# Router logits of the last block taken from attention's own products, with the scatters and row copies around them rearranged

## The edit

The logits of the last block are (x + projection) centred and times the gate weights. They are now built from two products. One is made from the normalised rows that attention already has transposed (GATE: four matmuls into bank 4 just after K, scaled back with the deviation). The other comes with the output projection: `w_out` times the centred gate weights is folded into 16 more columns of `wout_sb` at the start of the kernel. The logistic becomes an Exp on ScalarE and an add and a reciprocal on VectorE, so no table changes. The XT, XC, LOGIT and SIG pieces go. Seven of a turn's ten scatters stand before MASK 1; the ids of the next row pair are written between the two scatters of a pair. The routing takes 23 instead of 16 steps of the second class ahead of the last UN. ScalarE makes 23 of the 32 row pairs in attention and the last nine between expert tiles (before: 28 and four).

```diff
-        PE_TURN = [..., (0, COUNT, 0), ..., (-2, COUNT, 1), (-2, T, 8), (-3, XT, 0), ..., (-3, LOGIT, 0), ...
-                   (-1, MAX, 0), (-2, TR, 0), (1, K, 0), (-2, TR, 1), (-2, PR, 0), (-2, PR, 1), ...
+        PE_TURN = [..., (0, COUNT, 0), (-2, COUNT, 1), ...
+                   (-1, MAX, 0), (-2, TR, 0), (1, K, 0), (1, GATE, 0), (-2, TR, 1), (-2, PR, 0), (-2, PR, 1), ...
-        ACT_TURN = [..., (10, ROW_L, 0), ..., (9, XC, 0), ..., (9, LC, 0), ..., (9, SIG, 0), ...
+        ACT_TURN = [..., (9, ODDS, 0), ..., (13, GATE, 0), (10, ROW_L, 4)]
-        POOL_TURN = [(8, FETCH, 2), (3, MASK, 10), (4, SCATTER, 0), (3, MASK, 11), (4, SCATTER, 1), (8, FETCH, 3), (7, ROOT, 0), (9, FETCH, 0),
-                     (4, SCATTER, 2), (4, MASK, 1), (3, ROOT_L, 0), (4, MASK, 2), (4, SCATTER, 3), (4, SCATTER, 4), (4, MASK, 4), (4, SCATTER, 5),
-                     (4, MASK, 5), (9, FETCH, 1), (4, SCATTER, 6), (4, SCATTER, 7), (4, MASK, 7), (4, SCATTER, 8), (4, MASK, 8), (4, SCATTER, 9)]
+        POOL_TURN = [(8, FETCH, 2), (3, MASK, 10), (3, MASK, 11), (8, FETCH, 3), (7, ROOT, 0), (9, FETCH, 0), (4, SCATTER, 0), (4, SCATTER, 1),
+                     (4, SCATTER, 2), (4, SCATTER, 3), (4, SCATTER, 4), (4, SCATTER, 5), (4, SCATTER, 6), (4, MASK, 1), (4, MASK, 2),
+                     (3, ROOT_L, 0), (4, SCATTER, 7), (4, MASK, 4), (4, MASK, 5), (9, FETCH, 1), (4, SCATTER, 8), (4, MASK, 7), (4, MASK, 8),
+                     (4, SCATTER, 9)]
...
+                elif kind == GATE:                       # on TensorE
+                    pe.wait_ge(at["anT_ready"], b + 1)
+                    for u in range(2):
+                        for c in range(HC):
+                            last = nc.tensor.matmul(bank[4][:, u * E:(u + 1) * E], anT[:, c, u * P:(u + 1) * P], gwT_centred[:, c, :],
+                                                    start=(c == 0), stop=(c == HC - 1))
+                    last.then_inc(l["gate_done"], 1)
...
+                    if n == 1:                           # SCORE on TensorE
+                        pe.wait_ge(l["gated"], min(b + 2, B))
...
-                        last = nc.tensor.matmul(bank[n][:, 0:H], attT[:, n, c, :], wout_sb[:, c, :], start=(c == 0), stop=(c == HC - 1))
+                        last = nc.tensor.matmul(bank[n][:, 0:H + E], attT[:, n, c, :], wout_sb[:, c, :], start=(c == 0), stop=(c == HC - 1))
...
-        ROWS_AT = {(B - 1, 0): 1, (B - 1, 1): 1, (B - 1, 2): 5, (B - 1, 3): 4, (B - 1, 4): 4}   # and one at each other ROW_L from (12, 2) on
+        ROWS_AT = {... one at each ROW_L from (12, 1) on, two at (13, 3) and (14, 3), (15, 3): 4, (15, 4): 3}
...
+                if kind == GATE:                         # on ScalarE
+                    act.wait_ge(at["deviation_ready"], b + 1)
+                    act.wait_ge(l["gate_done"], b + 1)
+                    for u in range(2):
+                        t = 2 * b + u
+                        last = nc.scalar.activation(prob[:, t, :], bank[4][:, u * E:(u + 1) * E], ACT.Identity, scale=mean[:, t:t + 1])
+                    last.then_inc(l["gated"], 1)
...
-            dve.wait_ge(l["prob_ready"], a + 1)
+            dve.wait_ge(l["logits_ready"], CUT[a + 1] // 2)
             ranked = prob[:, ts, :]
+            yield from chain(dve, nc.vector.tensor_scalar(ranked, ranked, 1.0, None, ALU.add))
+            yield from chain(dve, nc.vector.reciprocal(ranked, ranked))
...
-        ROUTE_FROM, BEFORE_LAST = CUT[1] // 2 + 1, 16
+        ROUTE_FROM, BEFORE_LAST = (CUT[1] // 2, 5), 23
...
+                dve.wait_ge(l["gated"], b + 1)           # PR on VectorE
+                nc.vector.tensor_tensor(prob[:, t, :], bank[n][:, H:H + E], prob[:, t, :], ALU.add)
                 nc.vector.tensor_tensor(x_sb[:, t, :], bank[n][:, 0:H], x_sb[:, t, :], ALU.add).then_inc(at["x_done"], 1)
...
-            batch_logits(pe, B - 1)
             transpose_in(0)
...
+            pe.wait_ge(s["prob_ready"], 2)               # first block: the folded columns
+            for c in range(HC):
+                for h in range(HC):
+                    last = nc.tensor.transpose(bank[6][:, (c * HC + h) * P:(c * HC + h + 1) * P], wout_sb[:, c, h * P:(h + 1) * P], ident[:, :])
+            last.then_inc(gate_made, 1)
+            pe.wait_ge(gate_ready, 2)
+            for c in range(HC):
+                for h in range(HC):
+                    last = nc.tensor.matmul(bank[6][:, c * E:(c + 1) * E], woutT[:, (c * HC + h) * P:(c * HC + h + 1) * P], gwT_centred[:, h, :],
+                                            start=(h == 0), stop=(h == HC - 1))
+            last.then_inc(gate_made, 1)
```

More of the change, by code:

```diff
@@ L177, in macaron_block @@
         wv = sb("wv", [P, HC, H])
-        wout_sb = sb("wout_sb", [P, HC, H])
+        wout_sb = sb("wout_sb", [P, HC, H + E])
         ident_b = sb("ident_b", [P, P], BF16)
@@ L220, in macaron_block @@
         gw_centred = mix[0:E, 0, :]
+        woutT = left[:, 0, :]
         xl = [spare[:, r * W:(r + 1) * W] for r in range(PLACES_X)]
@@ L226, in macaron_block @@
         ids, idx = part_u, source
-        small = sb("small", [P, 11, E])
-        mixed_at, mixed_end, to_rest, threshold, start, ahead_of, spread, left_over, extra, from_mixed, from_rest = \
-            [small[:, k, :] for k in range(11)]
+        small = sb("small", [P, 9, E])
+        mixed_at, mixed_end, to_rest, threshold, start, ahead_of, spread, from_mixed, from_rest = [small[:, k, :] for k in range(9)]
+        left_over, extra = [tile_u[:, k * E // TOPK:(k + 1) * E // TOPK, :].rearrange("p t k -> p (t k)").bitcast(F32) for k in range(2)]
         upto, full = [base[:, a, :] for a in range(2)], [jump[:, a, :] for a in range(2)]
@@ L278, in macaron_block @@
         gw_ready = sem("gw_ready")
-        gwT_made = sem("gwT_made")
-        gwT_ready = sem("gwT_ready")
+        gate_made = sem("gate_made")
+        gate_ready = sem("gate_ready")
         halves_ready = sem("halves_ready")
@@ L289, in macaron_block @@
                        "xeT_ready", "gu_done", "silu_ready", "hid_ready", "weights_ready", "down_done", "ye_ready", "stats_done")
-        last_names = ("agg_ready", "root_step", "root_ready", "xn_transposed", "xnT_ready", "logits_done",
-                      "logits_ready", "prob_ready", "picks_ready", "counts_done", "counts_ready", "seg_step", "seg_ready", "slots_ready", "passed_ready",
+        last_names = ("agg_ready", "root_step", "root_ready", "gate_done", "gated",
+                      "logits_ready", "picks_ready", "counts_done", "counts_ready", "seg_step", "seg_ready", "slots_ready", "passed_ready",
                       "passed_transposed", "eid_ready", "row_ready", "ids_ready", "xe_transposed", "xeT_ready", "gu_done", "silu_ready",
@@ L294, in macaron_block @@
         at = {n: sem(f"{n}_at") for n in (
-            "ones_set", "wqk_ready", "moment_ready", "var_ready", "rstd_ready", "mixed", "gathered0", "gathered1",
+            "ones_set", "wqk_ready", "moment_ready", "var_ready", "rstd_ready", "deviation_ready", "mixed", "gathered0", "gathered1",
             "gathered2", "gathered3", "an_ready", "an_transposed", "anT_ready", "qk_done", "hi_ready", "left_ready",
@@ L375, in macaron_block @@
         SCORE, MAX, T, MASK, PV, UN, TR, PR = "score", "max", "scoreT", "mask", "pv", "untranspose", "transpose", "project"
-        STATS, AGG, ROOT_L, ROW_L, XT, XC, LOGIT, LC, SIG = "stats", "agg", "root l", "row l", "xt", "xc", "logit", "lc", "sig"
+        STATS, AGG, ROOT_L, ROW_L, GATE, ODDS = "stats", "agg", "root l", "row l", "gate", "odds"
         COUNT, PASSED, CC, ROUTE, SCATTER = "count", "passed", "cc", "route", "scatter"
-        PE_TURN = [(-1, SCORE, 3), (-2, PASSED, 0), (-2, T, 5), (-2, T, 6), (-1, SCORE, 4), (-2, PV, 0), (-1, SCORE, 5), (0, COUNT, 0),
-                   (-2, T, 7), (-2, COUNT, 1), (-2, T, 8), (-3, XT, 0), (-1, SCORE, 6), (-2, T, 9), (-1, SCORE, 7), (-2, PV, 1),
-                   (-2, T, 10), (-2, T, 11), (-1, SCORE, 8), (-3, LOGIT, 0), (-1, SCORE, 9), (-2, PV, 2), (0, V, 0), (-2, PV, 3),
+        PE_TURN = [(-1, SCORE, 3), (-2, PASSED, 0), (-2, T, 5), (-2, T, 6), (-1, SCORE, 4), (-2, PV, 0), (-1, SCORE, 5),
+                   (-2, T, 7), (-2, T, 8), (-1, SCORE, 6), (-2, T, 9), (0, COUNT, 0), (-2, COUNT, 1), (-1, SCORE, 7), (-2, PV, 1),
+                   (-2, T, 10), (-2, T, 11), (-1, SCORE, 8), (-1, SCORE, 9), (-2, PV, 2), (0, V, 0), (-2, PV, 3),
@@ L382, in macaron_block @@
                    (-1, SCORE, 10), (1, NORM, 0), (-1, SCORE, 11), (-2, UN, 0), (-2, UN, 1), (1, Q, 0), (-1, MAX, 0), (-2, TR, 0), (1, K, 0),
-                   (-2, TR, 1), (-2, PR, 0), (-2, PR, 1), (0, SCORE, 0), (-1, T, 0), (0, SCORE, 1), (-1, T, 1),
+                   (1, GATE, 0), (-2, TR, 1), (-2, PR, 0), (-2, PR, 1), (0, SCORE, 0), (-1, T, 0), (0, SCORE, 1), (-1, T, 1),
                    (-1, T, 2), (-1, T, 3), (0, SCORE, 2), (-1, T, 4)]
[L385 to L388, removed]
```

(90 more changed lines are left out.)

13 lines of the change are left out of this document (removed).

## What the kernel has to compute

```python
def ffn(h):                                   # h: layer norm of x, 4096 x 256
    p = sigmoid(h @ gate_w.T)                 # 16 experts
    p = p / sum(p)
    w, idx = top_k(p, 2)
    w = w / sum(w)
    gate, up = split(h @ gate_up_proj[e])     # each expert e: 256 -> 2 x 128
    y = (silu(gate) * up) @ down_proj[e]      # 128 -> 256
    return sum over the two experts of w * y

x = x + 0.5 * ffn(layernorm(x))
x = x + attention(layernorm(x), w_qkv, w_out) # softmax(q k / 4, causal) v, then @ w_out
x = x + 0.5 * ffn(layernorm(x))
```

## The kernel as it stood

| | before |
|---|---|
| median of 3 runs | 790.62 us |
| the profiled execution: its time, its span | 790.76 us, 789.0 us |
| PE busy | 662.5 us (84%) |
| DVE busy | 522.2 us (66%) |
| ACT busy | 428.7 us (54%) |
| POOL busy | 409.8 us (52%) |
| chain that ended last, by engine | PE 55%; DVE 18%; POOL 10%; issue 6%; ACT 5%; DMA 4% |
| granted TensorE clock, window 300 to 400 us | 1.00 |
| granted TensorE clock, windows 560 to 600 and 600 to 640 us | 0.74, 0.66 |

### One profiled run, no edit

One profiled execution on the slowest core, in us unless ns is written; L12 is line 12 of the kernel. 1 busy time (PEld: TensorE's weight loads), 2 busy tenths in 40 slices (PEclk: granted clock), 3 DMA queues, 4 the chain that ended last, 5 costly groups with the idle time before them and its releaser, 6 DMA issues.

```text
span 789.0 us, 17401 instructions
## 1 busy us (share of the span) xinstructions
PE 662.5 (84%) x5435; PEld 531.3 (67%) x5436; DVE 522.2 (66%) x1606; ACT 428.7 (54%) x1014; POOL 409.8 (52%) x541
## 2 busy tenths in 40 slices
PE   2728999998779999999999989898767688999990
PEld 1517999997547667677766667566444477899980
DVE  7888644444677877877787777965437563444687
ACT  1634666775226565555456644466347666566750
POOL 5224566674625545443455432345375677777770
PEclk9959999999899999999999999999876679999995
DMA  7793455668654433334434333234511434766899
GB/s 252 242 324 106 133 174 174 180 188 141 171 137 133 110 106 100 98 102 123 111 102 114 95 89 101 61 99 121 170 63 36 152 125 152 217 192 195 300 339 312
DMA packets 96920, 121.04 MB, mean 153 GB/s; under 512 B 12352, under 2 KB 83280, under 8 KB 96848
## 3 DMA queue, kind: packets, MB, share of 16 engines
q1 hardware_dynamic: 82992, 81.82, 34.2%
q0 software_dynamic: 13824, 38.29, 16.8%
q10 hardware_dynamic: 32, 0.02, 0.0%
HBM read 51.99 MB, written 38.34 MB: 114 GB/s over the span
## 4 chain that ended last, share of the span: by engine, by line
PE 55%; DVE 18%; POOL 10%; issue 6%; ACT 5%; DMA 4%; SPq 1%; DVEq 0%; POOLq 0%; ACTq 0%
PE bank L1531 7%; PE bank L1219 7%; PE bank L620 6%; PE bank L679 6%; POOL grouped L460 5%; DVE mx L1037 4%; PE bank L1538 3%; PE bank L1231 3%; PE bank L699 3%; PE bank L627 3%; PE bank L640 3%; DVE stats L1711 3%; POOL pr L516 2%; PE bank L665 2%; PE bank L1522 2%
## 5 line engine op out<-in xcount | busy, mean ns | idle before, releaser
L1037 DVE TENSOR_REDUCE mx<-bank 128x2 f32<-128x512 f32 (+1 forms) x192 | 129.1, 685 | 49.5 <-PE bank L643 48.0
L516 POOL TENSOR_SCALAR_AFFINE_SELECT pr<-pr 128x512 f32<-128x512 f32 x128 | 80.9, 649 | 148.1 <-ACT pr L809 147.6
L809 ACT ACTIVATE pr<-bank 128x512 f32<-128x512 f32 x192 | 106.0, 609 | 46.8 <-PE bank L679 23.0
L1371 POOL DMA_INDIRECT spare<-normed,source x80 | 77.0, 962 | 73.1 <-PE bank L1522 40.2
L1219 PE MATMUL bank<-xeT,shared 128*128 128x128 f32 x640 | 87.5, 281 | 4.6 <-ACT xeT L1273 4.6
L1186 POOL DMA_INDIRECT returned<-shared,source x80 | 77.7, 971 | 25.6 <-issue 17.1
L1531 PE MATMUL bank<-xeT,shared 128*128 128x128 f32 x640 | 85.4, 277 | 0.1
L1219 PEld LDWEIGHTS bank<-xeT,shared 128*128 128x128 f32 x640 | 80.6, 198 | 5.1 <-issue 5.0
L1531 PEld LDWEIGHTS bank<-xeT,shared 128*128 128x128 f32 x640 | 78.6, 194 | 0.5 <-issue 0.5
L679 PE MATMUL bank<-pr,v_sb 128*32 128x256 f32 (+1 forms) x1024 | 59.0, 351 | 18.6 <-POOL pr L516 18.1
L431 POOL DMA_INDIRECT gathered_rows<-grouped,slot x64 | 65.0, 1016 | 14.3 <-issue 14.1
(11 more groups left out here) (340 smaller groups left out, 1482.2 us busy)
## 6 DMA issues: line engine op xcount, KB each, us to landing
shared<-parts SPq DMA_DIRECT2D x154, 128.0 KB
grouped<-pr SPq DMA_DIRECT2D x80, 132.0 KB
spare<-grouped SPq DMA_DIRECT2D x80, 132.0 KB, 2.3
spare<-parts SPq DMA_DIRECT2D x70, 128.0 KB
shared<-returned SPq DMA_DIRECT2D x32, 256.0 KB, 5.2
normed<-shared SPq DMA_DIRECT2D x8, 512.0 KB, 3.3
wgu_sb<-_L_ffn_gate_up_proj_dram SPq DMA_DIRECT2D x8, 512.0 KB, 9.0
wd_sb<-in_L_ffn_down_proj_dram SPq DMA_DIRECT2D x8, 512.0 KB, 7.5
```

The costliest lines, as they stand in the source:

```text
L516: nc.gpsimd.affine_select(out=m, in_=m, compare_op=ALU.is_ge, fill=0.0, base=0, pattern=[[0, 4], [1, P]], channel_multiplier=-1).then_inc( ...
L809: nc.scalar.activation(dst.rearrange("p h n -> p (h n)"), bank[n % 3][:, :], ACT.Exp).then_inc(at["exp_ready"], 1)
L1037: nc.vector.tensor_reduce(mx[:, u, h0:h0 + nh], bank[3 + n % 2][:, :].rearrange("p (h k) -> p h k", h=nh), AX.X, ALU.max).then_inc(at["max ...
L1371: nc.gpsimd.indirect_dma_start(xe[r], None, normed, bass.IndirectOffsetOnAxis(source[:, j:j + 1], 0)).then_inc(xe_loaded[r], 16)
```

## A guess before measuring

The prediction took TensorE as the limit of a steady turn (21.67 us busy of 22.88). Its terms, 10 us (steady turns) + 7 us (last three) + 5 us (end), summed to 22 us less, giving 768 us, range 754 to 783.

## Measured

Change in run time: -3.6%.

The changed kernel takes 761.36 us (median of 8 runs, 758.1 to 763.3) against 789.42 us for the kernel before in the same job (8 runs): 28.1 us less, ratio 0.9637, 95% interval 0.9612 to 0.9662. The profiled execution took 760.75 us with a span of 759.0 us.

What follows compares the result with a forecast made beforehand.

Steps and rivals of the forecast that it cites:

- 10 us from steady turns: Steady attention turns: about 0.85 us less a turn over some 12 turns, 10 us in all.
- 7 us from the last three turns: Last three attention turns: five of ten scatters moved ahead of the masks save 2.5 us a turn, 7 us in all.
- 5 us from the end: End of attention: second-class slots come about 6 us sooner, but the tile loop also follows TensorE, so 5 us counted.
- 0.85 us a turn: Steady turn on TensorE: about 0.45 (transposes) + 0.5 (wait for the copy) - 0.1 (wider projection).
- The prediction's 0.5 us for that wait: Steady turn: TensorE's wait for the copy ahead of the small logit matmuls goes; the copy takes 0.49 us.
- the logit matmuls were to stay at 1.07 us: Steady turn on TensorE: logit matmuls keep their 1.07 us but read normalised rows that are there anyway.
- TensorE and the exponentials then limit it: Last three turns: moving five scatters takes about 6 us from a turn's masks, but TensorE and ScalarE's exponentials limit gain to 2.5.
- the slots of the second class: End: GpSimd waits 3.12 us for them; seven more steps ahead of VectorE's last attention work bring them about 6 us sooner.
- The second reason: End: fewer rows and no logit copy stand in ScalarE's way, helping the slots come about 6 us sooner.
- The folding of the gate weights into the projection: Kernel start: folding the weights costs under 2 us and hides in the first routing.
- The strongest way to the other side: Scatters hold masks 3 us a turn, new waits tie TensorE to ScalarE, late rows slow tiles: 795 us; chance of slower 0.04.
- The seven scatters ahead of the first mask: Last three turns, opposing case: they need 7 x 1.3 = 9 us, wait for ScalarE's late rows, hold masks 3 us a turn.

## Looking back

### Why the prediction was right, and which of its reasons were not

The prediction gave 768 us, 754 to 783, as the sum of 10 us from steady turns, 7 us from the last three turns and 5 us from the end. The time is 761.4 us, 28.1 us less than before. Below, a turn is one pass for one batch of two token tiles, counted 1 to 15; each begins with ScalarE's copy of the batch's maxima. Turns 13 to 15 hold the scatters, and "the end" is the stretch from the last such copy (the 16th) to the first gate-up matmul of the last block.

**The main cause of the outcome is the order of GpSimd's list.** With nothing but the new list the kernel before went from 792.3 to 775.7 us, 16.6 us of the 28. Two things are in it. Seven instead of three of a turn's ten scatters now stand ahead of the masks 1 to 8, and none between the masks 10 and 11: with the scatters back among the masks the changed kernel took 775.7 instead of 761.4 us, and the last three turns 82.97 instead of 71.00 us. And the last block's root moved behind the second mask: with the root back between the masks the kernel took 766.2 us and a steady turn 0.64 us more. The rest, about 11.5 us as the difference of the two, comes with the other parts; in turns 1 to 9, where it is chiefly the new logit path, it is 7.0 us (197.42 us with the new list alone, 190.44 us with everything).

**The steady turn: right in mechanism, short in size.** The prediction put TensorE as the bound and 0.85 us a turn for the transposes, the wait for the copy and the wider projection. The turn shrank by 1.80 us, from 22.88 to 21.08. Of that, 0.64 us is the root's place in GpSimd's list, which the prediction left out, and about 1.15 us is the logit path (22.24 us with the new list alone, against 21.08). That TensorE is the bound, and that a piece costs the turn just what the chain shows, was borne out twice. The transposes alone put back cost 0.44 us a turn. With the copy and the matmuls added to them the turn grew by 2.1 us, so the copy and the matmuls account for 1.67 us of it: 1.07 us are matmuls, and the wait for the copy is the remaining 0.6 us. The prediction's 0.5 us for that wait was sound. Two terms of the sum were missing. The waits of TensorE in a turn before were two, 0.6 us behind ScalarE's copy and 0.6 us behind a mask on GpSimd, and only the first was counted. And the logit matmuls were to stay at 1.07 us, but the new ones took 0.80 us. The 10 us for all steady turns came near the measured 13.3 us (turns 1 to 12) in part by luck: too little for a turn, but times 12, while only the eight turns 2 to 9 shrank by about this much; turn 1 grew by 1.5 us, and turns 10 to 12 lost 1.2 us together.

**The last three turns: right place, 7 us predicted, 11.8 us measured.** The step that failed is "TensorE and the exponentials then limit it": of about 6 us moved out of a turn's masks only 2.5 us were counted as gain. TensorE had waited 9.9 us for masks in turns 14 and 15 together, and waits 2.7 us after the change, so little stood in the way. The other term that the sum lacked is TensorE's clock. In these two turns it was granted 0.94 and 0.73 of full speed before and 1.00 and 0.87 after. With only GpSimd's list exchanged in the kernel before, TensorE was busy there for 39.05 instead of 43.90 us with the same matmuls (367 and 366 records), at 1.00 and 0.87; and with the scatters back among the masks of the changed kernel it was busy for 41.37 instead of 36.12 us (350 records in both), at 0.82 and 0.83. So about half of what the order of the scatters is worth in these two turns, 4.85 of 10.52 us and 5.25 of 10.36 us, is the same matmuls running faster, and the rest is TensorE standing idle for less time. What makes the clock fall was not tested: in turn 15 TensorE stood idle for 9.35 us before the change and for 9.60 us after it, at clocks of 0.73 and 0.87.

The page "Perfetto Trace Analysis" of the Trainium skill (section "Tensor Engine Instruction (MATMUL, LD_WEIGHTS)") says that GpSimd works strictly in the order of its list. The trace agrees: a scatter of 0.98 us in front of a mask of 0.63 us delays the mask, even though the same engine had idled 9.74 us shortly before.

**The end: near in size (5 us predicted, 6.0 us measured), wrong in one of its two reasons.** The prediction credited the slots of the second class, which were to come about 6 us sooner: by seven more routing steps ahead of the last division, and by fewer rows and no logit copy on ScalarE. The first of the scatters that wait for these slots did come 5.1 us sooner, 24.07 instead of 29.12 us after the last copy. But the steps were not what did it. Of the seven, two are the add and the reciprocal of the new logistic; and with the other five taken back (18 instead of 23) that scatter came after 23.62 us, and the kernel took 760.6 us, no more than the changed one. (Part of the 23.62 us is chance: the projection right behind the last copy took 2.10 us there and 3.79 us in the changed kernel. The changed kernel with the old logit path put back as unused work, with all 23 steps and a projection of 2.10 us, had the scatter after 22.44 us, but began the division after 22.2 us, where the one with 18 steps began after 20.4 us.) With 23 steps the chain runs through VectorE's routing and only then through the division and the projection. The second reason fits the trace of the kernel before, whose chain at the end passes through ScalarE's rows, the copy and the logit matmuls of the last batch but one, and, behind six scatters, the root of the last batch:

```profile
612.19 0.48 ACT act_rows L746
612.71 1.89 PE bank L564 x8
...
631.34 0.75 POOL rstd L448
```

The copy and the matmuls are gone from there after the change. So are two of the six scatters in front of the last root, a part of the change that the prediction did not name: with four of them the root waits for attention (1.99 us) and no longer for scatters. The new GpSimd list on the kernel before brought 2.2 of the 6.0 us (37.86 against 40.03 us), though taking the scatter order back from the changed kernel cost only 0.6 us (34.65 us). No run took the rows, the copy, the matmuls and the two scatters away one by one, so their shares are argued, not shown. The load of the sigmoid's table, 1.28 us before the change, is gone too, but it was no part of that chain: ScalarE idled for 4.15 us behind it and the copy that followed.

The page "ScalarE: Activation LUTs" of the Trainium skill (section "What ACT_TABLE_LOAD costs") gives about 1,283 ns for such a load; the trace before agrees with 1.28 us. The drain of about 1,380 ns that the page adds to each switch does not show there: a load starts at 236.45 us and the exponential behind it at 237.75 us.

**The set-up hid as predicted, as far as the traces can tell, but the first turn grew.** The folding of the gate weights into the projection was expected to cost under 2 us and to vanish in the first routing. The first gate-up of the first block came at 60.9 to 61.7 us in the six traces of kernels with the folding, and at 61.0 and 62.4 us in the two without; the first copy of the maxima at 235.2 to 236.5 us with it, and at 233.7 and 237.5 us without. So its cost lies within the spread. The first turn took 20.56 or 20.57 us in every kernel with the new path and 19.05 or 19.06 us in the two without. That is not the folding: ScalarE waits there for the new gate matmuls before it scales their result, and what it does next comes late. In the changed kernel,

```profile
237.96 0.44 ACT L747 ACTIVATE prob<-bank,mean 128x16 f32<-128x16 f32 x2 [1.94 <-PE bank L589]
...
240.70 3.05 ACT L790 ACTIVATE pr<-bank 128x512 f32<-128x512 f32 x6
```

the first exponential starts 5.52 us after the copy of the maxima, and before the change it did so after 4.02 us: the 1.5 us of the turn.

**The strongest way to the other side did not come about, except for that 1.5 us.** It had named the new waits between TensorE and ScalarE, and they cost 1.5 us in turn 1 and nothing that shows in a steady turn, where TensorE waits for nothing. The seven scatters ahead of the first mask do wait for late rows (2.44 us and 1.45 us in two of the turns), but the hole was deep enough: 6.26 us of idle time were still left before the first mask of turn 15. The nine row pairs made between expert tiles did not show either: from the first gate-up to the end it took 153.7 us, 154.1 us before.

**Why the parts do not add up to the total.** Work put back in steady turns showed fully in turns 2 to 9 and in part not in the total, since turns 10 to 15 gave some back: 3.1 us in turns 1 to 9 in the case of the transposes became 1.1 us. Those turns wait for VectorE's routing, for the transfer of the maxima and for masks, and their granted clock went either way (0.87 and 1.00 in turn 10 for nearly the same work). What decides the clock there stays open.

### What to carry to other kernels

An engine that is 52% busy can still hold up the one that is 84% busy, if its list has slack work right in front of what the other waits for: look for the engine's longest idle stretch and see whether the slack work can stand there. List all waits of the bounding engine in one steady turn, and not only the wait that the change is about; here two of 0.6 us stood side by side, and one swap of two entries removed the second. When a wait goes, compare the bounding engine's busy time for the same instructions as well: here about half of the gain of the reordered scatters lay in matmuls that ran at a higher granted clock. Moving a result earlier is worth nothing if its steps are put in front of something that the chain needs as well.

### What the runs showed of the hardware that was not expected

The same instructions on TensorE in the same turn ran at a granted clock of 0.87 in one kernel and 1.00 in another: 199 matmul records took 24.29 us in turn 10 of the changed kernel, and 199 took 21.71 us in turn 10 of the kernel with the root back between the masks. It was not one odd trace. In the three kernels whose steady turns took 21.08 us, the clock of turn 10 was 0.87 and the turn took 26.9 to 27.1 us; in the three with the new path whose steady turns were longer (21.53, 21.73 and 23.19 us), it was 1.00 and the turn took 25.7 to 26.0 us. In the changed kernel the clock stood at 0.50 of full speed (1.2 instead of 2.4 GHz) from about 439 to 446 us, in and behind a stretch in which TensorE waited for VectorE three times (1.26, 0.57 and 0.84 us). The kernels that kept the full clock had such waits there too, 1.26 and 0.84 us with the transposes put back. What makes the difference stays open.
